# Softmax sums stored as 256 runs after a transpose on VectorE, and V of the first block computed at other places

### What is the reference?

```python
S_ = jnp.einsum('bqd,bkd->bqk', Q, K)
S_ = jnp.tril(S_) / dk          # zeros above the diagonal, not minus infinity
A = jax.nn.softmax(S_, axis=2)
out = jnp.einsum('bqk,bql->bql', A, V)   # sum over k of A, times V of the same row
...
h = jnp.einsum('bsd,fd->bsf', x, _ternary(W1)) + b1
h = jax.nn.gelu(h, approximate=False)
out = jnp.einsum('bsf,df->bsd', h, _ternary(W2)) + b2
...
x = x + _L0_attn_ref(xn, ...) + _L0_ffn_ref(xn, ...)
```

### What does the change do?

After `final(1)` VectorE transposes `rr` in blocks of 32x32 into a new tile `rrt`. SyncE, no longer ScalarE, stores `rrt` in four DMAs, with 32 neighbouring elements in each run. In the third stage the calls of `values` and `attention` for the first block move: in P = 0 behind products 2 and 4 (before: 0 and 1), in P = 1 behind products 0 and 2 (before: 0 and 1).

```diff
+    rrt = sb("rrt", [128, NT], F32)
...
@@ sync_prog, ahead of the loads of w2q
+        sp.wait_ge(v_rt, 1)
+        for b in range(4):
+            sp.dma_start(rrd_h.ap()[:, 32 * b:32 * b + 32].rearrange("(c i) j -> i c j", c=2),
+                         rrt[32 * b:32 * b + 32, :].rearrange("i (c j) -> i c j", c=2)).then_inc(d_rs, 16)
+
         sp.wait_ge(d_w2d, 16 * NFT)
...
-        sp.wait_ge(d_rs, 16)
+        sp.wait_ge(d_rs, 16 * 4)
         load_rr(2)
...
@@ vector_prog
         final(1)
 
+        v.wait_ge(v_fin, 2)
+        v.transpose(rrt[:], rr[:]).then_inc(v_rt, 1)
+
...
-            if P < 2:
+            if P == 1:
                 attention(k0, 2)
                 v.wait_ge(v_v, k0 + 1)
             take(P, 1, 2, k1, 1)
             take(P, 1, 3, k0, 1)
             if more:
                 hsums(P + 1, 1)
-            if P < 2:
-                attention(k1, 4)
-                v.wait_ge(v_v, k1 + 1)
-            if P == 1:
-                wv_sums(slice(3, 5))
             take(P, 2, 4, k0, 1, False, 4)
             if more:
                 hsums(P + 1, 2)
+            if P == 0:
+                attention(k0, 5)
+                v.wait_ge(v_v, k0 + 1)
+            elif P == 1:
+                attention(k1, 5)
+                v.wait_ge(v_v, k1 + 1)
+                wv_sums(slice(3, 5))
             take(P, 3, 5, k1, 0, False, 2)
             if more:
                 hsums(P + 1, 3)
             take(P, 4, 6, k0, 0, False, 1)
             take(P, 4, 7, k0, 1, True, 5)
+            if P == 0:
+                attention(k1, 6)
+                v.wait_ge(v_v, k1 + 1)
             if more:
                 hsums(P + 1, 4)
...
@@ scalar_prog, first block of the second stage
-            if m == 8:
-
-                a.wait_ge(v_fin, 2)
-                a.dma_start(rrd_h.ap().rearrange("t p -> p t"), rr[:], allow_slow_non_contiguous=True).then_inc(d_rs, 16)
...
@@ tensor_prog, third stage
             product(P, 0, h(1, 1), w2q(1, 0), xq(1, 1), wq4(1, 0))
-            if P < 2:
-                values(2 * P)
+            if P == 1:
+                values(2)
             product(P, 1, h(0, 0), w2q(0, 1), xq(0, 0), wq4(0, 1))
-            if P < 2:
-                values(2 * P + 1)
             t.wait_ge(v_hx, 5 * P + 5)
             product(P, 2, h(1, 0), w2sum(0), xq(1, 0), wsum(0))
+            if P < 2:
+                values(3 * P)
             product(P, 3, h(0, 1), w2sum(1), xq(0, 1), wsum(1))
             product(P, 4, hsum(1), w2q(0, 0), xsum(1), wq4(0, 0))
+            if P == 0:
+                values(1)
             product(P, 5, hsum(0), w2sum(2), xsum(0), wsum(2))
```

More of the change, by code:

```diff
@@ L246, in build_program @@
     v_wx = sem("v_wx")
+    v_rt = sem("v_rt")
     v_xv = sem("v_xv")
```

### What does the profiler show before the change?

The page is one execution under the profiler, slowest core; times in us unless marked ns, Lnnn a source line. Parts: engine busy times, 40 slices in busy tenths (PEclk is TensorE's granted clock), DMA queues, the critical chain, the costliest instruction groups (busy, mean ns, idle before and its releaser), DMA issues.

```text
span 2570.4 us, 43027 instructions; the slowest of 8 cores (2552.4 to 2570.4 us)
## 1 busy us (share of the span) xinstructions
PE 2515.7 (98%) x15588; PEld 1493.6 (58%) x15588; DVE 1895.7 (74%) x2700; ACT 940.0 (37%) x1708; POOL 475.5 (18%) x349
## 2 busy tenths in 40 slices
PE   7999999999999799999999999999999999999999
PEld 3444445544444688888888886444444444444444
DVE  4555776678678577777777777788777787877785
ACT  3677666555444466666666664000000000000000
POOL 1011120001220456421122110121111111111110
PEclk9999999999999899999999999999999999999999
DMA  9577875343339522222232233354555555545541
GB/s 292 149 205 204 232 200 155 126 132 122 113 119 91 131 116 107 107 116 99 109 122 99 99 119 107 91 175 154 168 168 156 170 161 163 160 153 172 164 155 64
DMA packets 111103, 369.27 MB, mean 144 GB/s; under 512 B 19200, under 2 KB 35600, under 8 KB 97328
## 3 DMA queue, kind: packets, MB, share of 16 engines
q1 hardware_dynamic: 62976, 227.96, 27.0%
q0 software_dynamic: 21280, 73.50, 10.4%
q10 hardware_dynamic: 26640, 65.05, 9.9%
HBM read 251.09 MB, written 117.47 MB: 143 GB/s over the span
## 4 chain that ended last, share of the span: by engine, by line
PE 94%; DMA 2%; DVE 2%; issue 1%; SPq 0%; ACT 0%; DVEq 0%; ACTq 0%
PE ps L1218 29%; PE ps L1289 28%; PE ps L1128 18%; PE ps L1115 9%; PE ps L1295 7%; PE ps L1211 2%; PE ps L1095 1%; DMA xnt<-wkt 1%; PE ps L1163 1%; DMA out<-w2s 1%; PE ps L1270 0%; DMA w1s<-rrd 0%; DVE xnt L847 0%; SPq L429 0%; DVE w2s L833 0%
## 5 line engine op out<-in xcount | busy, mean ns | idle before, releaser
L1218 PE MATMUL ps<-xnt,w1s 128*128 128x256 f16 x3840 | 460.4, 273 | 14.1 <-issue 14.1
L1128 PE MATMUL ps<-xnt,r 128*128 128x512 bf16 (+3 forms) x2304 | 471.0, 361 | 0.0
L1218 PEld LDWEIGHTS ps<-xnt,w1s 128*128 128x128 fp8e4 x3840 | 376.5, 98 | 58.6 <-issue 14.4
L1218 PE MATMUL ps<-xnt,w2s 128*128 128x256 bf16 (+1 forms) x2880 | 354.5, 273 | 0.0
L1128 PEld LDWEIGHTS ps<-xnt,r 128*128 128x128 bf16 x2304 | 216.9, 98 | 221.9
L649 DVE TENSOR_REDUCE r<-ps 128x1 f32<-128x512 f32 (+3 forms) x288 | 183.8, 644 | 166.9 <-PE ps L1128 163.3
L1218 PEld LDWEIGHTS ps<-xnt,w2s 128*128 128x128 fp8e4 x2880 | 282.3, 98 | 33.3
L1058 ACT ACTIVATE r<-r,b1l 128x512 f16<-128x512 f32 x472 | 301.0, 717 | 0.0
L794 DVE TENSOR_TENSOR r<-ps,xnt 128x1024 f32<-128x1024 f32 x120 | 147.0, 1225 | 171.8 <-PE ps L1218 171.8
L958 ACT ACTIVATE ps<-ps,r 128x512 f32<-128x512 f32 (+3 forms) x288 | 180.1, 625 | 183.9 <-DVE r L649 182.5
L1115 PE MATMUL ps<-xnt,r 128*128 128x512 bf16 x1024 | 227.4, 383 | 6.3 <-ACT xnt L981 6.3
(11 more groups left out here) (139 smaller groups left out, 3179.2 us busy)
## 6 DMA issues: line engine op xcount, KB each, us to landing
hs<-r SPq DMA_DIRECT2D x60, 1024.0 KB, 3.8
r<-x SPq DMA_DIRECT2D x93, 512.0 KB, 6.2
xnt<-xs SPq DMA_DIRECT2D x30, 1024.0 KB, 6.0
w1s<-hs ACTq DMA_DIRECT2D x60, 512.0 KB, 7.1
r<-hs ACTq DMA_DIRECT2D x60, 512.0 KB, 7.2
w2s<-x SPq DMA_DIRECT2D x35, 512.0 KB, 4.1
w2s<-w1t POOLq DMA_DIRECT2D x32, 512.0 KB, 8.6
xs<-xnt SPq DMA_DIRECT2D x16, 1024.0 KB, 5.6
```

Source lines behind the costliest of these rows:

```text
L1128: m = t.matmul(b, qt[:, o:o + 128], xnt[:, c * 4096 + j * 512:c * 4096 + j * 512 + w], start=j == 0, stop=j == NJ - 1)
L1218: k = t.matmul(bank(b)[:, h * 256:(h + 1) * 256], w[:, j, f * 128:(f + 1) * 128], x[:, j, :], start=j == 0, stop=j == 3)
```

### How fast was the old version?

| what | value |
| --- | --- |
| time, median of 3 runs | 2575.01 us (2563.06 to 3065.89) |
| the profiled execution: time, span | 2571.97 us, 2570.4 us |
| spans of the eight cores | 2552.4 us (core 5) to 2570.4 us (core 0) |
| busy share: TensorE, VectorE, ScalarE, GpSimd | 98%, 74%, 37%, 18% |
| chain of work that ended last | TensorE 94%, DMA 2%, VectorE 2%, issue 1% |
| the store of `rr` (32 KB), from issue to landing | 71.1 us |
| a read of one row pair of `rrd`, median to landing | 3.2 us |

### What happened to the run time?

Change in run time: -0.61%.

The changed kernel takes 2553.1 us (median of 5 runs, 2550.83 to 2554.58). Its time is 0.9939 of the time before, with a 95% interval of 0.9918 to 0.996. The kernel before has a median of 2569.49 us over its 5 runs. One of these five (3065.89 us) and a few of the experiments' runs had the cores of a die at a lower clock; the medians count them, the ratios leave them out. The gain is about 16 us, and the spread of the times has shrunk too: the other four runs of the kernel before lie between 2563.06 and 2575.01 us.

The account below looks back on a forecast made before the run. The prediction took TensorE as the bound, busy for 98% of the span. From 2575 us it took 16 us for the store and 2 us for V's places: 2557 us, range 2542 to 2570.

Parts of the forecast that it names:

- TensorE is the bound, and only its idle time can give anything: Whole kernel: TensorE busy 98% of the span, chain of waits 94% TensorE; only places where it stands still can give.
- Early in the second stage TensorE stood still for 14.08 us: Start of second stage: TensorE's next instructions, coming by DMA, held up behind ScalarE's 71.1 us store of 8192 single elements.
- The prediction's strongest counter-case: Second stage's start: gap is code loading under other transfers, and new V places add waits; about 2580 us, no separate chance.
- Size of that term, 16 us: Start of second stage: gain from the new store, 11.5 us of gap plus about 4 us of clock, 16 us in all.
- 11.5 us of stop: Start of second stage: core 0's 14.08 us gap counted down to core 5's 2.56 us.
- about 4 us of slow clock behind it: Behind the gap on core 0: granted clock 0.83 for 15 us; about 4 us of the other 6.5 us gained.
- The form of the store, not its place, does it: Second stage's start: prediction said 256 runs of 128 bytes end long before 835 us; it didn't separate form from place.
- Computing V of the first block at the new places: V of the first block: 6.0 us of TensorE waits for VectorE's additions now behind products; net gain about 2 us.
- The predicted wait of the third product (product 2) for the sums of h: V of the first block: product 2 comes earlier and must wait for the sums of h, an estimated 2 to 3 us.
- The transpose costs well under 1 us: VectorE, at the new store: the transpose adds well under 1 us, and VectorE is not the limit there.

### Why was the prediction right?

**TensorE is the bound, and only its idle time can give anything: right.** On the profiled core 0 its busy time changed by 2.4 us of 2515.7; the time fell by 16 us.

**Early in the second stage TensorE stood still for 14.08 us inside a group of 16 matmuls, with no wait to show. The prediction read this stop as TensorE's instructions, held up behind the store of the softmax sums in single elements: right, and this is the main cause of the measured outcome.** Before, the store of 32 KB took 71.1 us to land, the records of its packets added up to 90.3% of the time of 16 DMA engines, no block of TensorE's instructions came for 50 us, and TensorE stood until 1.4 to 2.9 us after the block had landed, on each of eight cores. The store in 256 runs lands in 1.5 us, and the stop is gone. With the old store put back alone the stop returned (8.9 to 17.6 us) and the kernel took 2572.57 us, 0.9991 of before. With the new store alone it took 0.9943 of before. With the elements stored some 300 us later (at 1097.6 us in place of 792.7, on core 0) the stop went there, grew to 26.5 us on core 0, and the kernel took 2586.14 us, 1.0047 of before. That the elements make the block late is shown; how they do it inside the DMA engines stays open. The prediction's strongest counter-case, that the stop was the cost of loading code at this point under the other transfers, was right that it is code and wrong about the transfers: without the elements, the other transfers at this point left no stop.

**Size of that term, 16 us: right, in part by luck.** The second stage of core 0 fell from 806.9 to 790.0 us, by 16.9. The 16 us were 11.5 us of stop and about 4 us of slow clock behind it, and both parts were off, in opposite directions. I had counted the stop down to the 2.6 us that core 5 showed, taking them for a remainder that would stay; core 5's stop was the same cause with a smaller delay, and it went to zero as well, so the end of the stop gave 14.1 us. The rest was 2.8 us and not 4: a granted clock of 0.83 over 15 us is worth an estimated 2.6 us, and the prediction gave no working for more. The 16 us are also those of one core in one execution: over the cores the second stage fell by 2.8 to 17.6 us.

**The form of the store, not its place, does it: left open in the prediction, now shown.** With the 256 runs issued from ScalarE at the old moment the kernel took 0.9942 of before, with no stop. The place adds a smaller cost of its own in the trace: ScalarE's issuing took 3.39 us and TensorE waited 2.4 to 2.7 us for it.

**Computing V of the first block at the new places gives about 2 us net: the direction is right in the trace, the size small, and the time doesn't show it.** The prediction's own figures, 6.0 us of waits less 2 to 3 us for a product that comes earlier, leave 3 to 4 us and not 2; it names nothing for the difference. The third stage, averaged over the cores, fell from 985.9 to 981.4 us, by 4.5; with the new store alone it stayed at 985.9, and with V's new places alone it fell to 981.3. The predicted wait of the third product (product 2) for the sums of h, 2 to 3 us, came out at 1.3 us on all cores. On core 0 2.84 us of a later wait stand against it, where VectorE waits for the softmax sums that SyncE reads back in order behind the stores of output; this wait was 0.9 us before and ranges up to 3.1 us on the other cores. It is not V's places alone that lengthen it: with the new store alone, V at the old places, it was 2.11 us on core 0. That the order of SyncE's queue causes it is argued from the timeline, not tested. In the timed ratios, 0.9943 without V's places and 0.9939 with them have intervals that overlap, so this part isn't told apart from zero.

**The transpose costs well under 1 us: right.** It took 0.24 us on VectorE, off TensorE's path.

The predicted 2557 us was 4 us over the 2553.1 measured, and that is the starting point and not the gain: the prediction set out from 2575 us, the median of three runs, and the five runs have 2569.49. As a gain it forecast 18 us, and about 16 were measured. In the profiled executions core 0 became 18.1 us shorter: 16.9 in the second stage and 3.7 in the third, less 2.4 in the first stage, which ran longer though the change leaves it alone. Why the timed gain is some 2 us under the forecast isn't shown; single runs of the changed kernel differ by up to 4 us.

### What carries over to other kernels?

A stop of the bound engine inside a run of instructions with no semaphore between them, put down to "issue", can be its own code arriving late: look at the instruction queue's packets around it, and at what fills the DMA engines then. A store of 32 KB in single elements can cost far more than its bytes, on an engine that never waits for it; here a transpose of 0.24 us on VectorE, off TensorE's path, turned 8192 elements into 256 runs. Moving the store in time didn't help at the one other time that was tried: 300 us later, where blocks of instructions follow each other faster, it cost more.

### What did the runs show that I had not expected?

The same 32 KB did different harm at two times: 2.6 to 17.6 us of stop where groups of 512-column matmuls come before it, 9.3 to 26.5 us in one piece where 256-column ones do and blocks of instructions come every 12 to 15 us. That the pace of TensorE's instructions makes the difference is argued and not shown, since the two ranges overlap and the other transfers differ too. The slow clock adds to it: 0.52 granted in the 26 us of the long stop, 0.81 in the 15 us behind it. And eight cores with one program and like data differed by 18 us before (2552.4 to 2570.4 us), most of it the length of this one stop: their second stages took 792.8 to 807.6 us, and in the changed kernel 790.0 us on every core. That doesn't make the cores equal: in the changed kernel they still differ by 12.5 us (2539.8 to 2552.3 us), in the first stage (770.9 to 778.2 us from the start to the second stage) and the third (978.8 to 984.0 us).

Open: how the DMA engines share their time between the element packets and a block of instructions, which sets the delay of 15 to 30 us against the usual spacing before the second stage's stop, and its spread over the cores. A store of fewer elements was not run, so no price of one element is shown. In the run with the late elements ScalarE, too, stood for 8.1 and 4.8 us in the store's time, for something that its profile doesn't name; whether that was its own instructions is open.
